# Gated layers: the convolution's middle tap moved to ScalarE, the skip pre-added by GpSimd

**Profiler page.** One profiled execution on the slowest core, in us unless ns is written; L12 is line 12 of the kernel. 1 busy time (PEld: TensorE's weight loads), 2 busy tenths in 40 slices (PEclk: granted clock), 3 DMA queues, 4 the chain that ended last, 5 costly groups with the idle time before them and its releaser, 6 DMA issues.

```text
span 1420.5 us, 31978 instructions
## 1 busy us (share of the span) xinstructions
PE 1206.9 (85%) x12580; PEld 765.2 (54%) x12581; DVE 792.4 (56%) x1627; ACT 618.7 (44%) x1078; POOL 294.3 (21%) x329
## 2 busy tenths in 40 slices
PE   6697887979999898879689899879989869999982
PEld 3454554635555555656355555455555535666661
DVE  2776868565666522534557566567565653333335
ACT  3454544435555434433335455535445433333330
POOL 1202112002212140230512112012135206005006
PEclk9899999879999977999689999989999979999995
DMA  7000000040000010121500000000000002112112
GB/s 265 17 1 1 0 1 0 1 174 20 2 2 2 2 38 8 53 79 41 200 3 19 2 19 19 18 2 3 19 30 25 14 15 67 44 44 74 44 37 88
DMA packets 38059, 53.07 MB, mean 37 GB/s; under 512 B 4368, under 2 KB 32016, under 8 KB 36528
## 3 DMA queue, kind: packets, MB, share of 16 engines
q1 hardware_dynamic: 33328, 41.85, 8.6%
q0 software_dynamic: 4608, 9.45, 2.2%
HBM read 34.01 MB, written 17.27 MB: 36 GB/s over the span
## 4 chain that ended last, share of the span: by engine, by line
PE 66%; DVE 16%; ACT 7%; issue 5%; POOL 4%; DMA 2%; DVEq 0%; SPq 0%; POOLq 0%; ACTq 0%
PE ps L706 34%; PE ps L1067 6%; PE ps L1240 3%; PE ps L1057 3%; PE ps L1119 3%; DVE big L2102 2%; POOL big L630 2%; PE ps L784 2%; PE ps L774 2%; ACT big L1278 2%; PE ps L1237 2%; PE ps L980 2%; PE ps L977 1%; PE ps L963 1%; PE ps L991 1%
## 5 line engine op out<-in xcount | busy, mean ns | idle before, releaser
L706 PE MATMUL ps<-big 16*64 16x64 f32 (+6 forms) x4608 | 324.1, 313 | 34.3 <-ACT big L1278 8.8
L706 PEld LDWEIGHTS ps<-big 16*64 16x64 f32 (+4 forms) x4608 | 168.2, 154 | 135.3 <-issue 89.4
L706 PE MATMUL ps<-big,cst 128*128 128x376 f32 (+3 forms) x400 | 163.1, 534 | 51.5 <-ACT big L1366 21.9
L706 PEld LDWEIGHTS ps<-big,cst 128*128 128x128 f32 x400 | 74.6, 208 | 110.9 <-ACT big L1366 31.2
L1552 DVE TENSOR_REDUCE big<-ps 128x2 f32<-128x742 f32 (+1 forms) x96 | 88.6, 928 | 49.3 <-PE ps L706 37.1
L1278 ACT ACTIVATE big<-ps 128x744 f32<-128x744 f32 (+1 forms) x96 | 75.5, 787 | 92.7 <-PE ps L706 91.7
L1067 PE MATMUL ps<-big 128*128 x832 | 112.1, 278 | 4.1 <-ACT big L1436 2.2
L630 POOL DMA_INDIRECT big<-slot_y,slot_no x72 | 68.1, 945 | 224.0 <-DMA slot_y<-big 203.2
L2102 DVE TENSOR_TENSOR big<-ps,cst 128x768 f32<-128x768 f32 x64 | 58.3, 953 | 97.7 <-PE ps L706 97.7
L706 PE MATMUL ps<-big,lay 128*128 128x376 f32 x256 | 98.1, 518 | 13.5 <-DVE big L2123 7.9
L1067 PEld LDWEIGHTS ps<-big 128*128 128x128 f32 x832 | 102.7, 194 | 5.6 <-issue 5.6
(11 more groups left out here) (228 smaller groups left out, 2079.6 us busy)
## 6 DMA issues: line engine op xcount, KB each, us to landing
big<-slot_x SPq DMA_DIRECT2D x26, 256.0 KB
slot_y<-big SPq DMA_DIRECT2D x26, 256.0 KB
lay<-in_lay SPq DMA_DIRECT2D x8, 581.0 KB, 3.8
slot_x<-h_all SPq DMA_DIRECT2D x4, 1024.0 KB, 13.1
big<-in_w SPq DMA_DIRECT2D x2, 2048.0 KB, 10.7
big<-in_xcol SPq DMA_DIRECT2D x8, 289.8 KB
big<-in_b SPq DMA_DIRECT2D x1, 2048.0 KB, 17.0
big<-in_wa SPq DMA_DIRECT2D x1, 2048.0 KB, 7.6
```

The source lines that it names most:

```text
L706: return mm(out, w, x, start=True, stop=True)
```

**Old kernel.**

| | us |
|---|---|
| median of three runs | 1424.29 |
| the profiled execution's own time | 1422.33 |
| its span in the trace | 1420.5 |
| busy, whole span: PE / DVE / ACT / POOL | 1206.9 / 792.4 / 618.7 / 294.3 |
| busy, 90 to 120 us (end of one pair, middle of the next): PE / DVE / ACT / POOL | 20.51 / 25.88 / 14.65 / 9.79 |
| busy, 120 to 150 us: PE / DVE / ACT / POOL | 29.19 / 17.93 / 16.05 / 0.00 |

**Computes.**

```python
def _conv_module(x, ln_g, ln_b, w, b, cw, cb):
    mu = jnp.mean(x, axis=-1, keepdims=True)
    var = jnp.mean(jnp.square(x - mu), axis=-1, keepdims=True)
    xn = (x - mu) * jax.lax.rsqrt(var + 1e-05) * ln_g + ln_b
    h = jax.nn.silu(xn @ w + b)
    hp = jnp.pad(h, ((0, 0), (1, 1), (0, 0)))
    conv = hp[:, :-2] * cw[:, 0] + hp[:, 1:-1] * cw[:, 1] + hp[:, 2:] * cw[:, 2] + cb
    return h + conv

def _forward(x, ...):
    u, v = _conv_module(x, ...), _conv_module(x, ...)      # 256 columns each: two chunks of 128
    z = _conv_module(x, ...)                               # 128 columns: one chunk
    qk4 = z[..., None, :] * gamma + beta                   # four versions, each turned by _rotary
    quad_q, lin_q, quad_k, lin_k = ...
    ...
    gated = u_hat * v * jax.nn.sigmoid(u * v_hat)
    return _conv_module(gated, ...) + x

h = _L0_tok_ref(x, L0_tok_W, L0_tok_b)
h = h + _L0_attn_ref(_layernorm(h), ...)                   # so the output is h + layernorm(h) + conv
```

**Change tried.** The middle tap with its bias (`hs * fold + cb`) becomes an Identity activation on ScalarE behind the silus of the pair, with scale and bias per partition. VectorE keeps the two outer taps. GpSimd adds the layer's input `xl` to `h` once `xl` is there, before its cosine products, so VectorE's last addition brings in both skips and one addition is gone. Several semaphores of the stages behind are merged under shared names with shifted counts, with the same waits.

```diff
 # GpSimd
-                for _ in range(10):
+                for _ in range(5):
+                    yield
+                for l in lanes:
+                    pool.wait_ge(sem("n1_out"), n1(g, l))
+                    nc.gpsimd.tensor_tensor(g_buf(l, "h"), g_buf(l, "h"), g_buf(l, "xl"), ALU.add).then_inc(sem("residual"), 1)
+                for _ in range(5):
                     yield
 # ScalarE, in each of the five projections
                         go(g_buf(l, f"hs{c % 2}")[:, 1:T + 1], bank1(l, (c + 1) % 2)[:, 0:T], ACT.Silu,
                            bias=fold[:, c:c + 1]).then_inc(sem("silu"), 1)
+                    for l in lanes:
+                        act.wait_ge(sem("silu"), k1(g, l, c, 5))
+                        to = g_buf(l, "uv")[:, c * TP:c * TP + T] if c < 4 else g_buf(l, "z")
+                        go(to, g_buf(l, f"hs{c % 2}")[:, 1:T + 1], ACT.Identity, bias=vec(gat, CG, "cb", c),
+                           scale=fold[:, 6 + c:7 + c]).then_inc(sem("conv1"), 1)
                     yield
 # ScalarE, the output convolution
+                for l in lanes:
+                    act.wait_ge(sem("out_silu"), 2 * n1(g, l) - l % 2 - 1)
+                    go(g_buf(l, "z"), g_buf(l, "hs0")[:, 1:T + 1], ACT.Identity, bias=vec(gat, CG, "cb", 5),
+                       scale=fold[:, 11:12]).then_inc(sem("out_silu"), 1)
 # VectorE, in each of the five projections
                     for l in lanes:
-                        dve.wait_ge(sem("silu"), k1(g, l, c, 5))
-                        ts(dst(l), hs(l)[:, 1:T + 1], fold[:, 6 + c:7 + c], vec(gat, CG, "cb", c), ALU.mult, ALU.add)\
-                            .then_inc(sem("conv12"), 1)
-                    for l in lanes:
-                        dve.wait_ge(sem("conv12"), k1(g, l, 2 * c, 10))
-                        stt(dst(l), hs(l)[:, 0:T], taps(l, c)[0], dst(l), ALU.mult, ALU.add).then_inc(sem("conv12"), 1)
+                        dve.wait_ge(sem("conv1"), k1(g, l, c, 5))
+                        stt(dst(l), hs(l)[:, 0:T], taps(l, c)[0], dst(l), ALU.mult, ALU.add).then_inc(sem("conv2"), 1)
...
 # VectorE, the output convolution
                 for l in lanes:
-                    dve.wait_ge(sem("out_silu"), n1(g, l))
-                    ts(g_buf(l, "z"), g_buf(l, "hs0")[:, 1:T + 1], fold[:, 11:12], vec(gat, CG, "cb", 5),
-                       ALU.mult, ALU.add).then_inc(sem("out_conv"), 1)
-                for l in lanes:
-                    dve.wait_ge(sem("out_conv"), k1(g, l, 0, 4))
+                    dve.wait_ge(sem("out_silu"), 2 * n1(g, l) - l % 2 + 1)
                     stt(g_buf(l, "z"), g_buf(l, "hs0")[:, 0:T], taps(l, 5)[0], g_buf(l, "z"), ALU.mult, ALU.add)\
                         .then_inc(sem("out_conv"), 1)
...
-                for l in lanes:
-                    dve.wait_ge(sem("out_conv"), k1(g, l, 2, 4))
-                    tt(g_buf(l, "z"), g_buf(l, "z"), g_buf(l, "xl"), ALU.add).then_inc(sem("out_conv"), 1)
                 dve.wait_ge(sem("zeroed"), 64)
                 for l in lanes:
-                    dve.wait_ge(sem("out_conv"), k1(g, l, 3, 4))
+                    dve.wait_ge(sem("out_conv"), k1(g, l, 1, 2))
+                    dve.wait_ge(sem("residual"), n1(g, l))
                     tt(h3[:, g * L1 + l, 0:T], g_buf(l, "z"), g_buf(l, "h"), ALU.add).then_inc(sem("h_done"), 1)
```

More of the change, by code:

```diff
@@ L433, in edge @@
         def edge(what, g, p, i):
-            return 2 * EDGES.index((what.split("_")[0], g, p)) + i + 1
+            return SEQ + 2 * EDGES.index((what.split("_")[0], g, p)) + i + 1
         def lane_parts():
@@ L824, in softmax_part @@
                         pe.wait_ge(sem("values"), n - 1)
-                    project(bank2(what, n)[:, 0:T], K("mean"), h3[:, n, 0:T]).then_inc(sem("n4_mean"), 1)
+                    project(bank2(what, n)[:, 0:T], K("mean"), h3[:, n, 0:T]).then_inc(sem("norm_sum"), 1)
                 elif what == "var":
@@ L841, in softmax_part @@
                     if n >= 2:
-                        pe.wait_ge(sem("n5_rstd"), 2 * (n - 2) + 1)
+                        pe.wait_ge(sem("norm_rstd"), 2 * (n - 2) + 1)
                     elif n == 1:
@@ L868, in softmax_part @@
                 elif what == "var5":
-                    pe.wait_ge(sem("n5_sq"), n + 1)
+                    pe.wait_ge(sem("norm_sq"), n + 1)
                     if n + 3 < SEQ:
@@ L872, in softmax_part @@
                         pe.wait_ge(sem("queries_odd"), n + 4)
-                    project(bank2(what, n)[:, 0:T], K("mean"), s_buf("sq5")[:, 0:T]).then_inc(sem("n5_var"), 1)
+                    project(bank2(what, n)[:, 0:T], K("mean"), s_buf("sq5")[:, 0:T]).then_inc(sem("norm_var"), 1)
                 elif what == "turn":
@@ L891, in softmax_part @@
                 elif what == "place":
-                    pe.wait_ge(sem("n5_rstd"), 2 * SEQ - 1)
+                    pe.wait_ge(sem("norm_rstd"), 2 * SEQ - 1)
                     place(2, 2, slice(TT // 2, TT))
@@ L1131, in _ @@
                                 pe.wait_ge(sem("rows_kept"), 2 + SEQ + n4(g - 1, l))
-                            project(bank1(l, 0)[:, 0:NT], K("center"), frames(g, p, i)).then_inc(sem("n69_xc"), 1)
+                            project(bank1(l, 0)[:, 0:NT], K("center"), frames(g, p, i)).then_inc(sem("norm_sum"), 1)
                         else:
                             pe.wait_ge(sem("h_lin"), n4(g, l))
-                            project(bank1(l, 0)[:, 0:NT], K("center"), frames(g, p, i)).then_inc(sem("n69_xc"), 1)
+                            project(bank1(l, 0)[:, 0:NT], K("center"), frames(g, p, i)).then_inc(sem("norm_sum"), 1)
                     continue
@@ L1142, in _ @@
                             pe.wait_ge(sem("shifts"), 1)
-                        pe.wait_ge(sem("n69_sq"), edge(what, g, p, i))
-                        project(bank1(l, 1)[:, 0:NT], K("mean"), l_buf(l, "r0")[:, 0:NT]).then_inc(sem("n69_var"), 1)
+                        pe.wait_ge(sem("norm_sq"), edge(what, g, p, i))
+                        project(bank1(l, 1)[:, 0:NT], K("mean"), l_buf(l, "r0")[:, 0:NT]).then_inc(sem("norm_var"), 1)
                     continue
@@ L1215, in _ @@
                         mm(bank1(l, 0)[:, 0:NT], K("center"), l_buf(l, "x")[:, 0:NT], start=True, stop=False)
-                        mm(bank1(l, 0)[:, 0:NT], CL.of(w, "wo"), l_buf(l, "r1")[:, 0:NT], start=False, stop=True)                            .then_inc(sem("n78_xc"), 1)
+                        mm(bank1(l, 0)[:, 0:NT], CL.of(w, "wo"), l_buf(l, "r1")[:, 0:NT], start=False, stop=True)                            .then_inc(sem("n78_sum"), 1)
                 elif what in ("var0", "var1"):
@@ L1241, in _ @@
                                       l_buf(l, f"e{f}")[:, 0:NT], start=False, stop=(f == 1))
-                        last.then_inc(sem("n78_xc"), 1)
+                        last.then_inc(sem("n78_sum"), 1)
             pe.wait_ge(sem("rows_kept"), 2 + SEQ + L4 * G4)
@@ L1313, in softmax_part @@
                     if n > 0:
-                        act.wait_ge(sem("n5_var"), n)
-                    go(s_buf("sq5")[:, 0:T], s_buf("r")[:, 0:T], ACT.Square).then_inc(sem("n5_sq"), 1)
+                        act.wait_ge(sem("norm_var"), n)
+                    go(s_buf("sq5")[:, 0:T], s_buf("r")[:, 0:T], ACT.Square).then_inc(sem("norm_sq"), 1)
                 elif what == "var5":
@@ L1318, in softmax_part @@
                         nc.scalar.preload_act_table_set(LN_EXP)
-                    act.wait_ge(sem("n5_var"), n + 1)
+                    act.wait_ge(sem("norm_var"), n + 1)
                     if n > 0:
                         act.wait_ge(sem("n5_out"), n)
-                    go(s_buf("rstd5")[:, 0:T], bank2(what, n)[:, 0:T], ACT.Ln, bias=eps).then_inc(sem("n5_rstd"), 1)
-                    act.wait_ge(sem("n5_rstd"), 2 * n + 1)
-                    go(s_buf("rstd5")[:, 0:T], s_buf("rstd5")[:, 0:T], ACT.Exp, scale=-0.5).then_inc(sem("n5_rstd"), 1)
+                    go(s_buf("rstd5")[:, 0:T], bank2(what, n)[:, 0:T], ACT.Ln, bias=eps).then_inc(sem("norm_rstd"), 1)
+                    act.wait_ge(sem("norm_rstd"), 2 * n + 1)
+                    go(s_buf("rstd5")[:, 0:T], s_buf("rstd5")[:, 0:T], ACT.Exp, scale=-0.5).then_inc(sem("norm_rstd"), 1)
                 elif what == "norm5":
@@ L1449, in square @@
             def square(name, l, b, shift, count):
-                act.wait_ge(sem(name + "_xc"), count)
+                act.wait_ge(sem(name + "_sum"), count)
                 go(l_buf(l, "r0")[:, 0:NT], bank1(l, b)[:, 0:NT], ACT.Square, bias=shift).then_inc(sem(name + "_sq"), 1)
@@ L1464, in _ @@
                         if what.endswith("center"):
-                            square("n69", l, 0, 0.0, edge(what, g, p, i))
+                            square("norm", l, 0, 0.0, edge(what, g, p, i))
                         else:
-                            rstd("n69", l, 1, edge(what, g, p, i))
```

(27 more changed lines are left out.)

**Estimate beforehand.** The gated stage's waits run mostly through TensorE, so moved taps count in three places only: 1.5 us first pair, 2.1 us overlapping tails, 0.8 us last tail. 1424.3 less 4.4 gives 1419.9 us; predicted 1420.0 us, range 1414.5 to 1425.0 us.

**Outcome.** Run time went down by 0.55%.

The changed kernel takes 1417.91 us (median of 16), against 1424.78 us before on the same chip (median of 16). The ratio is 0.9945, with a 95% interval of 0.9927 to 0.9962: 0.55% faster. In a second comparison it took 1413.57 us against 1424.61 us, ratio 0.9914 (0.9881 to 0.9947). They are not the quotients of the two medians shown and differ from them by up to 0.3%. The single executions spread widely, from 1408.38 to 1423.17 us. The traced one is the longest of its 16 and is not typical, and that is a part of the story.

A forecast was written before the change was run, and what follows sets the result against it.

The forecast's parts named there:

- The direction and the size of the whole: Whole kernel: 4.4 us less; faster by over 0.2% given 0.62, within 0.2% 0.29, slower 0.09.
- the three tails that were to give 2.1 us together: Where one pair's output convolution overlaps the next pair's middle, three times: 0.7 us less each, 2.1 us in all.
- Relief in the overlapping tails: Output convolution beside GpSimd's multiplies: dropping two additions and two middle taps from VectorE gives about 3 us back.
- the later scaled copies: Two more Identities on ScalarE delay the copies feeding GpSimd, so its 7.34 us start later and rotary additions stay stretched.
- The third tail: Last of three stretches where output convolution overlaps the next pair; counted like the others at 0.7 us less.
- The price of the Identities: ScalarE, between the younger pair's last silu and the older pair's table load: two Identities put 1.2 us on the chain.
- First pair: Five projections without overlap: VectorE's 2.82 us each becomes ScalarE's 2.35 us; 1.5 us less in all.
- Last tail: Last pair's output, GpSimd idle: dropped additions give 0.51 us and the wait behind them 0.3 us, 0.8 us in all.
- GpSimd's additions are free: GpSimd's new additions run while TensorE is the chain and should cost nothing.
- The strongest contrary case: In three overlapping tails both 1.2 us delays reach the chain: 2.8 us added, 1427.1 us; slower was given 0.09.

**Why the prediction came out as it did.**

**The main cause.** The kernel is 0.55% faster (0.86% in a second comparison) because VectorE has one addition less per sequence at the end of each pair, where GpSimd's products run beside it and the chain waits for VectorE. With the skip alone pre-added by GpSimd, and every tap left on VectorE, the kernel took 1411.06 us against 1426.20 us, ratio 0.9907. With the output tap moved as well it took 1411.43 us, ratio 0.9898, the same within the noise. Moving the five projections' taps alone gave 0.9993 (0.9955 to 1.0030), no measurable gain, so the part with most of the moved work (40 of the 48 taps) shows no share in the result. That kernel has the merged semaphores as well, so they bring no measurable gain either. The ratios of the two fast kernels are larger than what their traces show in the gated stage itself, whose end came 9.4 and 9.5 us sooner; the rest is not accounted for.

**The direction and the size of the whole** (forecast 4.4 us less, 1420.0 us): the measured gain is 6.9 us, between 0.2% and 1%, and the time lies in the range. The closeness is in part luck: several terms of the sum missed, in both directions, and the three tails that were to give 2.1 us together lost 1.5 us in one trace of the change and gained 2.3 us in another.

**Relief in the overlapping tails** (forecast about 3 us given back in each, of which the later scaled copies were to take back some 1.1 us): larger than forecast in two of three. From the second output silu to the next pair's key transposes the chain took 16.66, 16.30 and 18.91 us before and 13.20, 13.21 and 18.33 us after, the same in both traces of the change. With the skip alone moved the first two were 14.01 and 13.79 us, so the dropped addition is worth 2.65 and 2.5 us of them. The forecast took the direct part: two additions need 0.99 us alone (in the last tail; the 0.51 us of the forecast was only their part in the chain) and 2.53 us beside GpSimd's products. But with the skip alone moved, only 1.7 us of each gain is VectorE being done sooner. The other 0.8 to 1.0 us came from TensorE: before, it waited 6.06 us for VectorE in the first tail, and the twelve matmul records behind the wait (two records to a float32 matmul) took 6.63 us at a granted clock of 0.60. With the skip moved the wait was 4.36 us and they took 5.67 us at 0.76. The forecast had no such term. On the slower additions, the Trainium skill, "SBUF — State Buffer", section "SBUF: two separate sides", says that VectorE operations with two SBUF inputs and GpSimd operations that read SBUF lock a shared port pair for a whole instruction. The trace agrees that they slow each other: an addition of VectorE goes from 0.5 to 1.27 us, and a product of GpSimd from 0.95 us (1.89 us for two, with VectorE idle) to 1.2 us (7.18 us for six). VectorE's operations with one input in PSUM are not slowed there: two take 0.98 us.

**The third tail** was put on a par with the other two, and that step failed. GpSimd starts its four products there 2.40 us after the silu (1.23 us before). Before, it then waited 1.8 us for h_all; now it goes straight on to its memsets for the softmax stage, and the next norm waits for those. The chain runs through GpSimd, and the relief is worth only 0.6 us (18.91 to 18.33 us), and 0.9 us with the skip alone moved (18.00 us).

**The price of the Identities** (forecast 1.2 us ahead of the table load, all told 0.7 us net gain per tail): the 1.2 us is exact (1.17 us in the chain), but the step was mis-sized by leaving out TensorE's clock. From the fifth projection's second silu to the second output silu the chain takes 8.68 us at 2.4 GHz without the two Identities and 9.86 us with them. When the clock falls behind TensorE's wait, it takes 10.3 to 10.4 us without, and 11.5 to 12.8 us with. In the first trace of the change all three tails had the fall and these stretches lost 8.6 us: 3 x 1.17 us for the Identities and 5.1 us for the clock, on top of the two smaller falls that the trace before already had. In its second trace they were 9.86, 11.54 and 12.79 us.

**What the longer wait does to the clock** is shown only in part. The Identities lengthen TensorE's wait from 2.19 to 3.36 us. Over the seven traces in which this wait is left empty (of the kernel before, of the change twice, and of four kernels with a part of it), the clock fell in 5 of 9 tails with the longer wait and in 7 of 12 with the shorter one, so the fall is no more frequent in them. Where it came it cost 1.6 to 1.7 us behind the shorter wait and 1.7 to 2.9 us behind the longer one. With only the projections' taps moved, the longer wait stood in all three tails and none had the fall. With the fifth tap back on VectorE two of three had it, but none of the stretches was above 10.4 us, and the kernel took 1409.59 us, ratio 0.9890 (0.9873 to 0.9906), against 0.9945 and 0.9914 for the whole change; the second of these has an interval that overlaps. With TensorE's wait filled with matmuls the granted clock stayed at 1.00 and the eight records of the output matmuls at 2.5 us in all three tails, against 3.9 to 4.2 us in the tails of the change that had the fall. As unfilled tails kept the clock too, that this was the filler's doing is not shown. That kernel took 1414.82 us, no less than the change, as the filler overran the wait by some 0.85 us a tail; whether a filler of the right length pays stays open.

**First pair** (forecast 1.5 us, since ScalarE would pace a projection at 2.35 us): the gain is 2.8 us (27.32 to 24.51 us). The failed step took ScalarE's mean durations as its pace. Two silus of 0.57 us each fill 1.03 us, because successive instructions overlap, and the four ScalarE operations of a projection follow in 2.08 us, as long as VectorE's four. The projection takes 2.09 us. That no gain shows in the kernel with these taps alone fits the tax on the tails, 3 x 1.17 us, but what made four of its ten executions 1430 to 1434 us long isn't known.

**Last tail** (forecast 0.8 us): 4.96 to 4.32 us, 0.64 us, and 0.92 us with the skip alone moved. Held.

**GpSimd's additions are free** (forecast: no cost while TensorE is the chain): held to 0.3 us. The eight take 7.7 us in all, and the stretches from key transposes to the fifth projection of the next pair were 40.3, 38.6 and 38.6 us before and 40.0, 38.9 and 38.9 us after.

**The strongest contrary case** (1.2 us ahead of the table load and 1.2 us on the scaled copies both reaching the chain, 1427 us): half of it came. The first 1.2 us reached the chain in full. The second did not: GpSimd's products start 1.16 us later, 2.40 us after the silu instead of 1.24 us, yet the stretch from that silu to the transposes is 13.2 us, shorter than the 14.0 and 13.8 us with the skip alone. Only in the third tail is it longer than with the skip alone, by 0.3 us. Moving the projections' taps alone did give four executions of 1430 to 1434 us, but also six of 1415 to 1423 us.

**What to carry to other kernels.**

Price a moved operation at the place where it lands in the receiving engine's order: six Identities ahead of three table loads cost 3.5 us of chain, more than the 2.8 us that the projections' taps gained in the first pair. An operation dropped where two engines fight for the same operands is worth its stretched time there, not its usual one, and what waits behind it may gain too. Where TensorE waits in the chain, look at the granted clock behind the wait in more than one trace before pricing it.

**What the runs showed of the hardware.**

The clock's fall differs between executions of one kernel, and between tails of one execution. After the same wait of 3.36 us TensorE ran eight matmul records in 2.5 us in one tail and in 4.1 to 4.2 us in others of the same trace. Between these tails the stretch up to the second output silu differs by up to 2.9 us (9.86 and 12.79 us). A wait of 2.19 us was also followed by the fall in 7 of 12 tails.

The part behind the gated stage, which no kernel here changes but for semaphore names, took from 1108.0 us (with the wait filled) to 1120.3 us (with the fifth tap back), and 1120.1 and 1114.2 us in two traces of the same kernel. The kernel before, without the merged semaphores, lies between them with 1117.1 us. One pair of traces therefore can't price a change of 7 us by its spans (1420.5 against 1421.3 us here); the stretch from the second output silu to the key transposes can, as it repeats to 0.02 us in kernels that have the same output part. What moves the later stages between executions was not tried.

Twenty float32 matmuls of 128 columns are 40 records and took 4.5 us at the upper clock, 0.22 us each.
